# A transformer block on eight cores: TensorE's matmuls on zeros at the start taken out

### What does this kernel compute?

```python
x = x + attention(layernorm(x))          # x: (4, 1024, 128) f32, 16 heads of 8
#   xn = layernorm(x) * ln_g + ln_b
#   q, k, v = xn @ Wq + bq, xn @ Wk + bk, xn @ Wv + bv
#   softmax(q k^T / sqrt(8)) @ v, no output projection
x = x + ffn(layernorm(x))
#   2 shared experts + the top 2 of 8 routed experts (128 -> 512 -> 128, exact gelu),
#   each behind an rmsnorm; gates are sigmoids of u @ centroids over their sum
```

### Which lines change?

The two calls of `keep_warm` at the start of TensorE's program are left out: sixteen matmuls on zeros ahead of the first turns, and two between v's projection and the first build. The matmuls on zeros of the score steps stay, and v is still projected ahead of the builds.

```diff
-WARM_FIRST, WARM_STACKS, WARM_MAXIMA, WARM_STEP = 16, 2, 2, 1
+WARM_MAXIMA, WARM_STEP = 2, 1
...
             pe.wait_ge(cold_set, 1)
-            keep_warm(WARM_FIRST, misc)
             pe.wait_ge(ident_ready, 1)
...
-            keep_warm(WARM_STACKS, bank[1])
             for n in range(BUILDS):
                 build(n)
```

### Where does the old version spend its time?

How to read it: one execution, slowest core, us unless ns; L and a number is a source line. 1 busy time by engine, 2 the same in 40 slices (tenths; PEclk the granted TensorE clock), 3 DMA queues, 4 the chain that set the end, 5 groups by cost and what they waited for, 6 DMA issues and landing times.

```text
span 189.6 us, 4326 instructions; the slowest of 8 cores (188.9 to 189.6 us)
## 1 busy us (share of the span) xinstructions
PE 179.7 (95%) x1426; PEld 102.2 (54%) x1426; DVE 153.3 (81%) x292; ACT 135.6 (72%) x288; POOL 90.8 (48%) x179
## 2 busy tenths in 40 slices
PE   6789998999999999999999999998999999999993
PEld 2254212333333333333334336878999988889992
DVE  1878999999998999999996724769969976496994
ACT  3167613988887888888887994865878796955960
POOL 7469877777667556666667500022223500053530
PEclk9998888888888888888888888888888888888999
DMA  4999702242222435220000000008000005200000
GB/s 97 245 304 350 271 4 64 63 115 64 64 63 66 114 73 146 36 84 0 4 2 4 0 3 2 0 2 225 0 0 3 3 3 148 73 0 3 0 28 28
DMA packets 18077, 13.07 MB, mean 69 GB/s; under 512 B 9896, under 2 KB 14088, under 8 KB 18056
## 3 DMA queue, kind: packets, MB, share of 16 engines
q1 hardware_dynamic: 18056, 12.80, 25.2%
HBM read 10.72 MB, written 2.05 MB: 67 GB/s over the span
## 4 chain that ended last, share of the span: by engine, by line
PE 80%; DVE 7%; DMA 4%; issue 3%; ACT 2%; SPq 1%; POOL 1%; POOLq 0%; DVEq 0%; ACTq 0%
PE o_ps L1128 22%; PE slot L1096 11%; PE ring L1112 10%; PE slot L1170 5%; PE slot L1173 5%; PE slot L1172 5%; PE ring L1219 5%; PE ring L1221 4%; PE ring L1222 4%; DMA x_res<-x 2%; DMA stacks<-mparts 2%; PE ring L1075 1%; DVE halfmax L770 1%; PE o_ps L1037 1%; PE slot L1136 1%
## 5 line engine op out<-in xcount | busy, mean ns | idle before, releaser
L643 ACT ACTIVATE probs<-ring 128x512 f32<-128x512 f32 x128 | 69.3, 596 | 16.9 <-PE ring L1112 16.3
L770 DVE TENSOR_REDUCE halfmax<-slot 128x2 f32<-128x1024 f32 x64 | 77.2, 1224 | 5.0 <-PE slot L1096 1.7
L1128 PE MATMUL o_ps<-probs,vst 128*32 128x256 f32 x512 | 46.2, 444 | 0.2 <-ACT o_all L623 0.2
L946 DVE TENSOR_TENSOR hid_low<-hid,hid_high 128x256 fp32r<-128x256 f32 (+1 forms) x68 | 37.1, 568 | 10.2 <-ACT hid_high L659 10.1
L654 ACT ACTIVATE hid<-slot,given 128x256 f32<-128x256 f32 (+1 forms) x68 | 32.4, 517 | 14.4 <-PE slot L1173 14.0
L1112 PE MATMUL ring<-stacks 64*128 64x256 bf16 x256 | 28.8, 302 | 0.7 <-DMA stacks<-mparts 0.7
L1096 PE MATMUL slot<-stacks 64*128 64x512 bf16 x128 | 28.0, 434 | 0.6 <-DVE halfmax L770 0.5
L517 POOL TENSOR_SCALAR negmax<-halfmax 128x1 f32<-128x1 f32 x64 | 17.6, 288 | 19.0 <-DVE halfmax L770 18.7
L549 POOL TENSOR_TENSOR acc<-acc,gated 128x256 f32<-128x256 f32 (+1 forms) x11 | 10.4, 941 | 29.2 <-DVE gated L969 29.2
L1219 PE MATMUL ring<-hid_high,w_high 128*128 128x256 f32 (+1 forms) x68 | 22.7, 333 | 1.2 <-DVE hid_low L946 1.2
L1096 PEld LDWEIGHTS slot<-stacks 64*128 64x128 bf16 x128 | 6.2, 93 | 31.8 <-issue 25.7
(11 more groups left out here) (150 smaller groups left out, 230.2 us busy)
## 6 DMA issues: line engine op xcount, KB each, us to landing
w_raw<-w SPq DMA_DIRECT2D x20, 256.0 KB, 6.0
stacks<-scr SPq DMA_DIRECT2D x12, 144.0 KB
gate_in<-gates_scr SPq DMA_DIRECT2D x2, 640.0 KB, 5.7
stacks<-mparts SPq DMA_DIRECT2D x64, 0.5 KB, 2.2
picks_in<-picks SPq DMA_DIRECT2D x1, 768.0 KB, 8.5
gate_in<-gates_scr SPq DMA_DIRECT2D x2, 384.0 KB, 5.4
scr<-k_parts SPq DMA_DIRECT2D x1, 576.0 KB, 4.4
x_res<-x SPq DMA_DIRECT2D x2, 256.0 KB, 4.2
```

Of the source, the lines that this page charges most:

```text
L643: held(A(probs[:, u % PROBS_RING, 2 * d + a, :], ring[m % 3][:, :], ACT.Exp, scale=SCALE), s2_full, m + 1).then_inc(exp_done, 1)
L770: held(V.tensor_reduce(halfmax[:, u % MAX_RING, :, tile, of_keys], slots[n % SLOTS][:, :, :], AX.X, ALU.max, negate=True), s1_full, n + 1) ...
L946: ins = V.tensor_tensor(hid_low[:, n % 2, k, 0:size], hid[:, n % 2, k, 0:size], hid_high[:, n % 2, k, 0:size].bitcast(F32), ALU.subtract). ...
L1128: last = mm(o_ps[VCOLS * h:VCOLS * (h + 1), 0:QUERIES], vst[:, c, head, :], probs[:, u % PROBS_RING, c // 2 * 2 + a, at], start=(c == 0), ...
```

### How long did it take before?

| | before |
|---|---|
| median of 3 runs | 191.1 us (191.0 to 191.29) |
| profiled execution: its time / its span | 191.13 us / 189.6 us |
| spans of the 8 cores | 188.9 to 189.6 us |
| TensorE busy | 179.7 us, 95% of the span |
| VectorE busy | 153.3 us, 81% |
| ScalarE busy | 135.6 us, 72% |
| granted TensorE clock, mean | 0.836 to 0.841 |
| granted clock in the 40 slices of 4.74 us | 0.9 or more in the first 3 and the last 3, 0.8 in between |
| chain of waits, TensorE's share | 80% |

### What happened to the run time?

Slower: a run takes 1.3% more time than it did.

The changed kernel took 193.5 us (median of 6 runs, 192.85 to 194.09) beside 191.19 us of the kernel before: a ratio of 1.0126, 95% interval 1.0071 to 1.0181. That is 2.3 us slower. The ratio is taken over executions in which the two halves of the chip (dies, cores 0 to 3 and 4 to 7) were about equally fast; those in which one die was slower took 192.85 to 194.09 us. The profiled execution took 193.57 us, its span is 192.0 us on the slowest core.

What follows compares the result with a forecast made beforehand. Up to about 31 us one chain was taken to bind, with TensorE ending its waits from 10.5 to 15.5 us; 2.0 - 0.1 - 0.2 = +1.7 us gave 192.8 us, range 191.6 to 194.4 us.

Steps and rivals of the forecast that it cites:

- The low level lasts 4 to 7 us from the first turn: Start of TensorE: second turns and projections take twice as long until the clock rises at 13.3 to 16 us; likeliest 2.0 us lost.
- The two matmuls ahead of the builds return 0.1 us: Before the builds: removing 0.51 us of zeros returns only 0.1 us, as the last first-pair build waits for VectorE's third part.
- The fall to 0.8 may be put off by some us: Builds and scores: less early work delays the granted clock's fall, so they run faster until the maxima bind; 0.2 us gained.
- the way to the other side: TensorE rises by 11 us, costing 0.2 us; the fall comes several us later, giving 0.7 us: 190.6 us; faster 0.08.

### Why was the prediction right on the outcome, and what it missed?

The main cause is the clock level at which TensorE starts its first real work. Without the sixteen matmuls on zeros the transposes of x and q's projection run at 1.2 GHz: four turns take 1.08 us in place of 0.63 us, q's projection 1.67 us in place of 0.87 us. They stand on the chain of waits (the work that ended last, followed back), and the end follows one to one: on the slowest core it is 171.2 us from the first score step to the end before and 171.3 us after. With the sixteen put back alone the kernel was as fast as before (ratio 1.0007, and 1.0014 on another chip); with sixteen thin ones of 32 columns it stayed slow (1.0168); with the sixteen in and a delay of 1.9 us, nine more matmuls on zeros ahead of q's projection, it was as slow (1.0139, and 1.0141). These were measured on chips where the clock does not fall later; the kernels without full-size zeros at the front had spans 2.4 to 2.8 us longer there, on the mean of all cores (178.1 to 178.8 us against 175.7 and 176.0 us).

Point by point, the forecast being 192.8 us, 1.7 us slower, and the measurement 193.5 us, 2.3 us slower:

- *The low level lasts 4 to 7 us from the first turn and costs 1.4 to 2.8 us, likeliest 2.0.* The mechanism is right, the size was too large for the cores that count. From the first turn to v's first matmul the four cores that set the time needed 1.0 to 1.4 us more (1.26 us on the slowest, where the rise came 3.8 us after the first turn, at 13.66 us), and the other four 1.6 to 2.4 us more. The Trainium skill, "TensorE: Matmul & The Clock Gate", § What's actually happening, says that the throttled state is the default and that activity releases it; the trace agrees, with weight loads 0.8 us apart before and 0.43 us after the rise.
- *The two matmuls ahead of the builds return 0.1 us.* They return nothing that was measured: the kernel with the front ones alone took 178.57 us beside 178.79 us with both, and with an interval of half a per cent either way 0.1 us could not be seen. The builds (the matmuls that put the stacks together) wait for VectorE's parts of k: before, the last part ended at 17.41 us and its build began at 17.55 us, after, at 19.70 and 19.84 us.
- *What was missing:* VectorE's chain does not only shift. It was moved behind GpSimd's subtractions of the weights, and one of its own took 1.09 us instead of 0.69 us. From v's first matmul to the first score step it is 0.44 us longer on the slowest core, and 5.4 us against 5.0 us on the mean of the eight. That this is GpSimd's doing is shown: with its subtractions held back until the parts of k were made the stretch took 4.4 to 4.8 us, against 5.2 to 6.3 us without. It is no gain to be had by itself: the first scores came about 1 us earlier and the end did not; in the trace GpSimd makes up its postponed work ahead of the row maxima.
- *Luck:* on the slowest core x landed 0.59 us later than on the slowest one before. It does so with and without the change. The time of that execution owes little to it, as another core, whose first turn came at 9.28 us, ended only 0.1 us earlier. But in the sum for the slowest core a large term that came out 0.7 us too small, a missing one of 0.44 us and this landing partly cancel, so the closeness of 1.7 and 2.3 us is in part luck.
- *The fall to 0.8 may be put off by some us, for 0.2 us.* Here the step was wrong, and the way to the other side, priced at 0.7 us, was far too small. On the slowest core the fall came at about 17.1 us in place of 15.5 us and gained nothing, as TensorE waited for VectorE in the builds. But on four of eight cores it never came, which made them about 10 us quicker. The kernel was slower only because in every one of the recorded runs two cores at least fell. In another series of runs, where the kernel before took 191.3 us, no core fell in two of four runs of the changed kernel and it took 179.8 and 180.9 us; in the other two one pair fell and it took 192.6 and 194.0 us. The kernel before fell on all eight cores in six of its seven executions there, and on six cores in the seventh. So the range of 191.6 to 194.4 us held the time, but the chance of 0.08 for faster rested on a mechanism mis-sized by more than ten times.

What decides whether a pair falls was not settled. The runs meant to tell the front zeros from the later builds met a chip without the fall. That the cores without the front zeros rise at different times (12 to 15 us after the start), and so no longer reach the dense work together, is a guess, and that spread alone does not tell one execution of the changed kernel from another: the first builds began between 16.01 and 18.00 us where four cores fell, and between 16.07 and 18.27 us where none did.

### What carries over to other kernels?

Work that only keeps TensorE busy while it waits for its first input is paid back where the first real matmuls stand on the chain of waits: compare the spacing of equal matmuls ahead of and behind the rise, and count only what lies on the chain. A time that is the slowest of eight cores must be read core by core: here the cores of the changed kernel that still fell lost 1.2 to 2.7 us and those that no longer fell gained about 10 us, and the median showed only the first. Shifting a chain by 2 us also changes which engines meet; look for instructions that became longer, and not only later.

### What did the runs show of the hardware?

- The granted clock of a trace reads 1.00 while TensorE still starts at its low level: with the front zeros in, the weight loads of matmuls of 512 columns start 0.43 us apart up to 6.5 us, at a granted clock of 1.00. A later loss of the level does appear, as 0.50.
- The level can be lost within microseconds: sixteen matmuls on zeros up to 8.3 us, then waits of 1.22 us and 0.59 us around four transposes, and the clock was at 0.50 from 11 to 14.2 us. Two of the eight cores of that run lost it, after first waits of 1.22 and 1.27 us; the others kept it, after 0.71 to 0.92 us and after 1.53 to 2.26 us. So sixteen were not always enough (178.5 us against 174.5 us for two cores of one run), and the length of the wait alone does not say when.
- The fall to 0.81 comes to pairs of cores (0 and 1, 2 and 3, 4 and 5, 6 and 7), not to whole dies, and stays for most of the kernel: the pairs 2, 3 and 6, 7 in one execution, 0, 1 and 4, 5 in another (194.19 us), one pair alone in others. The Trainium skill, "TensorE: Matmul & The Clock Gate", § Seeing it yourself, tells of a peak-current limit that takes the whole die to 13/16 of the clock; the size agrees with 0.81, the reach does not, with cores 0 and 1 at 1.00 beside 2 and 3 at 0.84 on one die.
- Chips differ: the kernel before took 191.2 and 191.3 us in two series of runs, and 178.8 and 179.1 us on two chips on which no core fell.
